# Moving the feed-forward bias products, and with them weight loads, scratch stores, a spare PSUM bank and the order of the last outputs, in a two-layer kernel

**Profiler page.** The page is one execution under the profiler, slowest core; times in us unless marked ns, Lnnn a source line. Parts: engine busy times, 40 slices in busy tenths (PEclk is TensorE's granted clock), DMA queues, the critical chain, the costliest instruction groups (busy, mean ns, idle before and its releaser), DMA issues.

```text
span 1545.0 us, 31140 instructions
## 1 busy us (share of the span) xinstructions
PE 1302.2 (84%) x9368; PEld 886.1 (57%) x9368; DVE 1268.3 (82%) x4138; ACT 1227.9 (79%) x3366; POOL 943.4 (61%) x1472
## 2 busy tenths in 40 slices
PE   6888888787888657799489999999999999999986
PEld 4555656465666534343156666666666666666665
DVE  3267988889796898378779999999999999999985
ACT  2356879788796978577478988989989999999985
POOL 0226464544646463057788778778778777787762
PEclk9989999999898967799789999999999999999998
DMA  3348586776768697269601101111101111011233
GB/s 112 108 165 297 202 312 206 270 254 233 268 214 296 226 356 262 69 174 298 249 22 34 44 12 44 44 44 34 41 15 45 44 42 36 16 40 44 68 97 109
DMA packets 152391, 210.31 MB, mean 136 GB/s; under 512 B 68256, under 2 KB 105504, under 8 KB 152096
## 3 DMA queue, kind: packets, MB, share of 16 engines
q0 software_dynamic: 36864, 134.76, 25.0%
q1 hardware_dynamic: 114240, 70.93, 16.5%
q10 hardware_dynamic: 1120, 2.64, 0.4%
HBM read 168.97 MB, written 26.74 MB: 127 GB/s over the span
## 4 chain that ended last, share of the span: by engine, by line
PE 25%; ACT 17%; issue 6%; DVE 2%; POOL 1%; DMA 0%; SPq 0%; ACTq 0%; DVEq 0%; POOLq 0%
ACT lo_s_ps L1779 5%; PE lo_h_ps L1593 4%; PE lo_qk_ps L1487 4%; PE lo_s_ps L1545 3%; PE lo_o_ps L1583 2%; ACT L1868 2%; ACT prepared_then_rounds L1839 2%; ACT prepared_then_rounds L1793 2%; PE lo_ft_ps L1565 2%; ACT lo_sq L1761 2%; PE lo_v_ps L1493 2%; PE lo_h_ps L1605 1%; PE lo_s_ps L1532 1%; ACT prepared_then_rounds L1787 1%; PE lo_o_ps L1515 1%
## 5 line engine op out<-in xcount | busy, mean ns | idle before, releaser
L343 POOL DMA_INDIRECT wide<-in_table,l_idx x128 | 129.4, 1011 | 218.4 <-DVE l_idx L825 134.1
L1779 ACT ACTIVATE lo_s_ps<-lo_s_ps,lo_nmx,lo_rn 128x128 f32<-128x128 f32 x504 | 219.3, 440 | 2.1 <-DVE lo_nmx L2093 1.7
L343 POOL DMA_INDIRECT l_rows<-in_table,l_idx x128 | 125.2, 978 | 90.8 <-DVE l_idx L832 54.5
L1968 POOL TENSOR_TENSOR lo_de_kS<-lo_de_S,lo_de_ops 128x384 f32<-128x384 f32 x128 | 155.4, 1214 | 10.0
L448 PE MATMUL l_S<-pre,l_AT 128*128 128x144 f32 (+3 forms) x832 | 133.4, 314 | 25.9 <-ACT l_AT L657 25.8
L783 DVE CUSTOM_DVE_ANT_0 wide<-wide,xn_tok 128x128 f32<-128x128 f32 x512 | 148.9, 355 | 6.2 <-DMA wide<-in_table,l_idx 5.3
L666 ACT ACTIVATE wide<-wide,l_act 128x128 f32<-128x128 f32 x512 | 153.1, 387 | 1.0
L666 ACT ACTIVATE l_rows<-l_rows,l_act 128x128 f32<-128x128 f32 x512 | 153.1, 387 | 1.0
L448 PEld LDWEIGHTS l_S<-pre,l_AT 128*128 128x128 f32 (+2 forms) x832 | 121.0, 214 | 54.1 <-ACT l_AT L657 39.8
L783 DVE CUSTOM_DVE_ANT_0 l_rows<-l_rows,xn_tok 128x128 f32<-128x128 f32 x512 | 149.8, 355 | 2.0 <-issue 1.8
L424 PE MATMUL l_log<-l_xT,top_in 128*128 128x512 f32 (+1 forms) x192 | 116.3, 699 | 19.1 <-ACT l_AT L657 13.5
(11 more groups left out here) (328 smaller groups left out, 3655.9 us busy)
## 6 DMA issues: line engine op xcount, KB each, us to landing
lo_VE<-lo_V SPq DMA_DIRECT2D x64, 128.0 KB, 3.0
scratch_ops<-prepared_then_rounds SPq DMA_DIRECT2D x4, 1792.0 KB, 7.2
lo_de_ops<-scratch_ops SPq DMA_DIRECT2D x16, 448.0 KB, 4.1
lo_de_qo<-scratch_qo SPq DMA_DIRECT2D x16, 256.0 KB, 4.6
scratch_qo<-prepared_then_rounds SPq DMA_DIRECT2D x7, 512.0 KB, 8.4
x_tok<-in_x SPq DMA_DIRECT2D x8, 256.0 KB, 5.2
wide<-in_table,l_idx POOLq DMA_INDIRECT x128
l_rows<-in_table,l_idx POOLq DMA_INDIRECT x128
```

What stands on the lines that cost most here:

```text
L343: pool.indirect_dma_start(rows[L][:, r % SLOTS, p, :], None, a[f"table{L}"], bass.IndirectOffsetOnAxis(ap=at[:, p:p + 1], axis=0)).then_in ...
L1779: ins = act.activation(here, here, ACT.Exp, scale=rn[:, v % 2, j, 2 * k + e:2 * k + e + 1], bias=nmx[:, j, e, k:k + 1], accum_out=sums[:, ...
L1968: link(pool.tensor_tensor(kS[:], both, by_key(n, U0, 3), ALU.mult))
```

**Starting point.**

| | before |
|---|---|
| median of 3 runs | 1546.48 us (1541.81 to 1546.84) |
| time of the profiled execution | 1546.84 us |
| span of its profile | 1545.0 us |
| PE busy | 1302.2 us (84%) |
| DVE busy | 1268.3 us (82%) |
| ACT busy | 1227.9 us (79%) |
| POOL busy | 943.4 us (61%) |
| mean granted TensorE clock | 0.936 of full speed |

**Task.**

```python
x = L0_attn_x
xn = _layernorm(x, axis=-1)
s = _L0_attn_ref(xn, ...)
g = _silu(_L0_ffn_ref(xn, ...))          # four trees, the path of each token is followed
x = x + s * g
xn = _layernorm(x, axis=-1)
s = _L1_attn_ref(xn, ...)                # gated delta rule, gate = silu(hidden @ Wg.T)
g = _silu(_L1_ffn_ref(xn, ...))          # two blocks of _layer
x = x + s * g

def _layer(x, wqkv, qs, ksc, wo, lg, lb, w1, b1, w2, b2):
    h = shift_token(x)
    q, k, v = jnp.split(h @ wqkv, 3, axis=-1)     # then to heads
    q, k = rotary_xpos(l2norm(q) * qs, l2norm(k) * ksc)
    x = x + local_attention(q, k, v) @ wo          # windows of 64, heads merged
    h = shift_token(x)
    h = (h - mu) / jnp.sqrt(var + 1e-05) * lg + lb
    h = h @ w1 + b1
    a, g = jnp.split(h, 2, axis=-1)
    x = x + (a * gelu(g)) @ w2 + b2
    return x
```

**Change tried.**

- The twelve matmuls that give `lb @ w1` and the two additions to `b1` leave the end of `layer0_phase` and go to the end of `prepare_phase`, behind its last gate matmul; `b1` gets a tensor of its own instead of a place in `wide`.
- SyncE starts the load of the weights into `wide` without waiting for the last level-5 gather.
- The last two stores of gates, and the last store of `ow`, are issued by SyncE instead of ScalarE.
- The memset of `hT`'s first column moves from the start of `prepare_phase` to the start of `local_phase`, and TensorE waits for GpSimd's memsets there before its first matmul.
- The second half of unit 0 is projected into `qk_ps` like all others, and no more into `s_ps`.
- At the end, part 7 is multiplied, added and stored before the pieces of `y_last`; the piece of three comes before the piece of one, and each of the two is stored by two DMAs.

```diff
@@ -308,7 +307,6 @@
             sp.wait_ge(spread[4].sem, spread[4].after(NT - 1))
-            sp.wait_ge(got[5][(NT - 1) % SLOTS].sem, got[5][(NT - 1) % SLOTS].after((NT - 1) // SLOTS))
             for k in WEIGHTS:
...
@@ -488,17 +486,6 @@
                 ins.then_inc(f_turned.sem, 1)
-
-            def bias():
-                pe.wait_ge(weights_in, 16 * len(WEIGHTS))
-                pe.wait_ge(acc_read.sem, acc_read.after(NG - 2))
-                for L_ in range(LAYERS):
-                    for side in (0, 1):
-                        for k, (at, wd) in enumerate(HCH):
-                            c, n = COLS["lnb1"] + L_, 6 * L_ + 3 * side + k
-                            ins = pe.matmul(acc[NG % 2][0:wd, 0, n:n + 1], m["w1"][:, L_, side * HID + at:side * HID + at + wd],
-                                            m["cols"][:, c:c + 1], start=True, stop=True)
-                ins.then_inc(multiplied.sem, 1)
 
...
@@ -539,8 +526,6 @@
                     z(h)
-                if g == NG + 4:
-                    bias()
                 if on(g - 5):
...
@@ -929,12 +914,6 @@
 
-            dve.wait_ge(multiplied.sem, 1)
-            for wd, ks in ((P, (0, 1)), (HCH[2][1], (2,))):
-                chunks = lambda ap: ap.rearrange("p (a k) -> p a k", k=3)[0:wd, :, ks[0]:ks[-1] + 1]
-                dve.tensor_tensor(chunks(m["b1"]), chunks(acc[NG % 2][:, 0, 0:6 * LAYERS]),
-                                  chunks(m["cols"][:, COLS["b1"]:COLS["b1"] + 6 * LAYERS]), ALU.add)
-
 
...
@@ -973,6 +952,7 @@
         ctx.used += [z_stored.sem, x_stored.sem]
+        multiplied = st("bias_multiplied")
         gated, gate_silued, gate_stored = st("gated"), st("gate_silued"), m["gate_stored"]
...
@@ -1016,13 +996,13 @@
 
-            def keep(c, both=True):
+            def keep(c):
                 sp.wait_ge(dve_done.sem, dve_done.after(2 * c + 1))
...
                 sp.dma_start(rows, ops[:, c % 2].rearrange("p (s n) x -> p s (n x)", n=CB // 2)).then_inc(kept[c % 2].sem, 16)
-                for k, z in enumerate((qt, ow) if both else (qt,)):
+                for k, z in enumerate((qt, ow)):
                     sp.dma_start(scr["qo"][c, :, k], z[:, c % 2].rearrange("p n i g d -> p (n i g d)")).then_inc(kept[c % 2].sem, 16)
...
@@ -1050,7 +1030,9 @@
                 keep_gate(g)
-            keep(T // CT - 1, False)
+            keep(T // CT - 1)
+            for g in range(NG - 2, NG):
+                keep_gate(g)
             sp.wait_ge(late.sem, 16 * len(m["late"]))
...
@@ -1069,6 +1051,15 @@
                 pe.matmul(bank[g % 3][:], m["WgT"][:], m["xT_pad"][:, g * SG:(g + 1) * SG, TAPS - 1:], start=True, stop=True).then_inc(gated.sem, 1)
+            pe.wait_ge(gate_silued.sem, gate_silued.after(6))
+            for L_ in range(LAYERS):
+                for side in (0, 1):
+                    for k, (at, wd) in enumerate(HCH):
+                        s = COLS["lnb1"] + L_
+                        n = 6 * L_ + 3 * side + k
+                        ins = pe.matmul(bank[0][0:wd, n:n + 1], m["w1"][:, L_, side * HID + at:side * HID + at + wd],
+                                        m["cols"][:, s:s + 1], start=True, stop=True)
+            ins.then_inc(multiplied.sem, 1)
 
...
@@ -1114,14 +1105,6 @@
                 act.activation(gate_buf[g], bank[g % 3][:], ACT.Silu).then_inc(gate_silued.sem, 1)
-
-            def keep_gate(g):
-                act.wait_ge(gate_silued.sem, gate_silued.after(g))
-                act.dma_start(scr["gate"][2 * g:2 * g + 2].rearrange("b r t -> r b t"), gate_buf[g].rearrange("p (b t) -> p b t", t=T)).then_inc(gate_stored.sem, 16)
-
-            def keep_answers(c):
-                act.wait_ge(pool_done.sem, pool_done.after(2 * c + 1))
-                act.dma_start(scr["qo"][c, :, 1], ow[:, c % 2].rearrange("p n i g d -> p (n i g d)")).then_inc(kept[c % 2].sem, 16)
 
...
@@ -1165,9 +1148,6 @@
                     silu_gate(k)
-            for g in range(NG - 2, NG):
-                keep_gate(g)
-            keep_answers(T // CT - 1)
 
...
@@ -1175,9 +1155,6 @@
             pool.memset(lnhd[:], -0.5 * math.log(HD)).then_inc(lnhd_set.sem, 1)
-            pool.wait_ge(lnhd_set.sem, 1)
-            pool.memset(m["hT"][64:P, :, 0:1], 0.0).then_inc(lnhd_set.sem, 1)
-            pool.wait_ge(lnhd_set.sem, 2)
             pool.wait_ge(gates_ready.sem, 1)
...
@@ -1287,6 +1264,11 @@
                 dve.wait_ge(dve_done.sem, dve_done.after(n))
+            dve.wait_ge(multiplied.sem, 1)
+            for wd, ks in ((P, (0, 1)), (HCH[2][1], (2,))):
+                pick = lambda ap: ap.rearrange("p (a k) -> p a k", k=3)[0:wd, :, ks[0]:ks[-1] + 1]
+                dve.tensor_tensor(pick(m["b1"][:]), pick(bank[0][:, 0:6 * LAYERS]),
+                                  pick(m["cols"][:, COLS["b1"]:COLS["b1"] + 6 * LAYERS]), ALU.add)
 
...
@@ -1354,7 +1336,6 @@
         LAST = U - 1
-        qk_of = lambda u, i: s_ps if (u, i) == (0, 1) else qk_ps
         qk_bank = lambda k: o_ps if k == 2 else ft_ps
...
@@ -1466,25 +1447,25 @@
             sp.wait_ge(last_ready.sem, last_ready.after(0))
-            sp.dma_start(rows(out)[:, NT - 2:NT, :], y_last[:, :, 3, :]).then_inc(y_stored.sem, 16)
-            sp.wait_ge(last_ready.sem, last_ready.after(1))
-            for h in (0, 1):
-                sp.dma_start(rows(out)[:, NT - 8 + h:NT - 2:2, :], y_last[:, h, 0:3, :]).then_inc(y_stored.sem, 16)
-            sp.wait_ge(last_ready.sem, last_ready.after(2))
             sp.dma_start(rows(out)[:, tiles(7), :], by_tile(u_buf(7))).then_inc(y_stored.sem, 16)
-            sp.wait_ge(y_stored.sem, y_stored.after(8))
+            for k, s0, s1 in ((1, 0, 3), (2, 3, 4)):
+                sp.wait_ge(last_ready.sem, last_ready.after(k))
+                for h in (0, 1):
+                    sp.dma_start(rows(out)[:, NT - 8 + 2 * s0 + h:NT - 8 + 2 * s1:2, :], y_last[:, h, s0:s1, :]).then_inc(y_stored.sem, 16)
+            sp.wait_ge(y_stored.sem, y_stored.after(9))
 
...
         def _(pe):
+            pe.wait_ge(consts.sem, 1)
             def project(u, i):
...
                 n = 2 * u + i
-                if n >= 2:
-                    pe.wait_ge(parts.sem, n if n > 2 else 1)
+                if n:
+                    pe.wait_ge(parts.sem, n)
                 at = slice(i * P, (i + 1) * P)
                 for k in (0, 1):
-                    ins = pe.matmul(qk_of(u, i)[:, k, :], hT[:, u % 2, at], m["wqkv"][:, u // B, k * INNER:(k + 1) * INNER], start=True, stop=True)
+                    ins = pe.matmul(qk_ps[:, k, :], hT[:, u % 2, at], m["wqkv"][:, u // B, k * INNER:(k + 1) * INNER], start=True, stop=True)
                 ins.then_inc(qk_full.sem, 1)
...
@@ -1519,8 +1500,6 @@
                 pe.wait_ge(k_kept.sem, k_kept.after(v, j + 1))
-                if (v, j) == (0, 0):
-                    pe.wait_ge(parts.sem, parts.after(0))
                 if (v, j) == (LAST, 1):
...
@@ -1594,8 +1573,6 @@
             def center(w):
-                if w == 0:
-                    pe.wait_ge(consts.sem, 1)
                 pe.wait_ge(y1_ready.sem, y1_ready.after(w))
...
@@ -1951,6 +1928,9 @@
             chd = Chain(ctx, nc, pool, "de_pool", 0)
+            cleared = st("pool_cleared")
+            pool.memset(hT[64:P, :, 0:1], 0.0).then_inc(cleared.sem, 1)
+            pool.wait_ge(cleared.sem, 1)
             pool.memset(S[:, 0], 0.0)
...
@@ -2076,13 +2056,13 @@
                 dve.wait_ge(crossed.sem, crossed.after(u, i + 1))
-                dve.tensor_tensor(heads_of(u, i), heads_of(u, i), rot(u, i, 0, 0, DH), ALU.mult).then_inc(rotated.sem, 1)
+                dve.tensor_tensor(heads, heads, rot(u, i, 0, 0, DH), ALU.mult).then_inc(rotated.sem, 1)
 
...
                     dve.wait_ge(f2_full.sem, f2_full.after(u - 1, 2 * i + 2))
-                dve.tensor_tensor(c1[:, i, :], flat(qk_of(u, i)[:]), c2[:], ALU.add).then_inc(parts.sem, 1)
+                dve.tensor_tensor(c1[:, i, :], flat(qk_ps[:]), c2[:], ALU.add).then_inc(parts.sem, 1)
 
...
@@ -2236,12 +2216,12 @@
             output(LAST)
+            multiply(7)
+            add_x(7)
             multiply_last(0, 3, 4)
+            add_last(0, 3, 1)
             multiply_last(3, 4, 5)
             add_last(3, 4, 2)
-            multiply(7)
-            add_last(0, 3, 2)
-            add_x(7)
 
...
@@ -2249,6 +2229,7 @@
         m2["tab"] = m["tab"].rearrange("p (l a c t j) -> p l a c t j", l=LAYERS, a=2, c=2, t=2)
+        m2["b1"] = ctx.enter_context(nc.sbuf_tensor("b1_local", [P, 6 * LAYERS], F32))
         m2["ident16"] = ctx.enter_context(nc.sbuf_tensor("ident16", [P, P], BF16))
...
@@ -2382,7 +2363,7 @@
 WEIGHTS = [k for k in SHAPES2 if k not in ONCE2]
-WIDE = dict({k: SHAPES2[k] for k in WEIGHTS}, qT=[P, 2, HEADS // 2, T], kT=[P, 2, HEADS // 2, T], tab=[P, LAYERS * 2 * 2 * 2 * DH], b1=[P, 6 * LAYERS])
+WIDE = dict({k: SHAPES2[k] for k in WEIGHTS}, qT=[P, 2, HEADS // 2, T], kT=[P, 2, HEADS // 2, T], tab=[P, LAYERS * 2 * 2 * 2 * DH])
```

(7 more changed lines are left out.)

**Estimate beforehand.** Phases run in turn, so a seam delay is paid in full unless the next phase has slack: 2.5 + 2.3 + 0.4 + 3.5 + 1.3 = 10.0 us on 1546.5, so 1556.5; 1556 us expected, between 1548.5 and 1564.

**Effect.** Slower: a run takes 0.91% more time than it did.

| | before | after |
|---|---|---|
| median, same chip | 1544.29 us (1541.81 to 1546.84, 4 runs) | 1557.90 us (1556.31 to 1561.40, 4 runs) |
| ratio | | 1.0091, 95% interval 1.0061 to 1.0120 |
| profiled execution, its span | 1546.84 us, 1545.0 us | 1542.85 us, 1541.0 us |
| its mean granted TensorE clock | 0.936 | 0.938 |

A forecast was written before the change was run, and what follows sets the result against it.

The forecast's parts named there:

- the weights' term: End of first phase: weights issued nine microseconds earlier share DMA engines with last level-5 gathers, delaying last tile 0 to 6 us; 2.5 taken.
- the stores' term: Seam before the last phase: three more issues moved from ScalarE to SyncE, at 0.75 us each, add 2.3 us.
- wait for the memsets: First round of the last phase: TensorE waits for GpSimd's memsets, 0.4 us.
- no spare bank: First round of last phase: second half of first query-key product waits for the sum ending at 759.29; 3.5 us on the chain.
- order of the end: Kernel end: two small VectorE operations and one more output issue stand behind the later three-quarter piece; 1.3 us.
- bias products moved: Both seams: removing twelve bias products from the first saves nothing visible; at the second they end near 748, inside SyncE's issues.
- The strongest way to no change: Gathers lose nothing to weights, first rounds' slack swallows 3.9 us; leaves 3.6 us, 1550 us; chance within 0.3%: 0.14.

**Why the prediction was right, and where its terms were off.**

The changed kernel took 1557.90 us where 1556 was forecast, 13.6 us more than before where the forecast had 10.0. The direction and the range held, and so did the mechanism of four of the five terms; of these the weights' term was less than half of what it should have been and the stores' term 0.6 us too small. At the end of the kernel one part of the mechanism was missed, the landing of the last store, and the term was 1.0 us too large, which made up for a third of the error in the weights' term. The main cause is the weight load that no longer waits for the last gather: that line alone made the kernel 0.55% slower (8.4 us), and with it put back the changed kernel was 0.46% slower than before instead of 0.91%. The other half is the seam before the last phase, 2.9 us longer because SyncE issues three more stores there, and the first round of the last phase, 4.2 us longer mainly because its second product waits for the only bank.

| part | forecast | what the traces show |
|---|---|---|
| weights among the last gathers | 2.5 us | end of the first phase 4.4 us later (that line alone) and 6.7 us later (whole change) |
| three more issues on SyncE | 2.3 us | seam of 6.62 to 6.90 us instead of 3.29 to 4.11: 2.9 us |
| wait for the memsets | 0.4 us | 0.5 us |
| no spare bank | 3.5 us | 3.6 us in the first round, 3.1 us of it left at the last unit |
| order of the end | 1.3 us | 0.3 us |
| bias products moved | 0 | 0: their additions end before SyncE's last issue |

- **The weights.** The prediction said that they would go out 9 us earlier, into the last level-5 gathers, and delay the last tile by 0 to 6 us, and took 2.5. The first half is what the profile shows: issued at 578.38, with level 4 spread at 578.36. The 2.5 was picked within its range without a working from the bytes, and it was mis-sized: 4.4 and 6.7 us. From the end of that spreading to the last gather's landing it took 9.3 us with the weights late (mean of five traces) and 15.2 and 18.3 us with all of them early, so 5.9 and 9.0 us; in the kernel before VectorE had about 1.1 us in hand (it took up the rows at 608.71, and they had landed by 607.63), and the rest came out as 4.96 and 7.63 us of idle time. What should have been written is the price by bytes. While both loads ran, the DMA engines moved 359 GB/s in the changed kernel (4.67 MB in 13 us) and 390 GB/s with that one line alone (5.07 MB). At these rates the weights' 3.52 MB take 9.8 and 9.0 us, an estimate; measured were 9.0 and 5.9. The trace with 5.9 had fewer bytes of gathers left (2.78 MB against 3.16, both from about a microsecond before the spreading's end), which may make up part of that gap. With only 1.57 MB early the landing moved by 4.4 us, with 4.0 to 4.4 us by the same rates. The Trainium skill, page "DMA: Bandwidth & Descriptors", section "Queues, rings and completion order", says that each DMA engine takes turns between the queues for which it has work, packet by packet. The trace agrees in that both were served side by side, with 48.7% of the engines for the gathers' queue and 47.8% for the weights' in the 13 us from 577 on; the turn by packets it doesn't show. Issuing the load from another engine didn't let it go behind the gathers, it gave it half the DMA engines. By the whole-kernel timing this part is worth 7 to 8.4 us, by the two traces 4.4 and 6.7; the interval of the timing with that line alone (0.35 to 0.76% of 1531.8, so 5.4 to 11.6 us) holds the larger and leaves the smaller just outside, whose trace is that of the fastest of ten executions.
- **The stores.** Three more issues were priced at 0.75 us each from a row of six gate stores. In the changed kernel the two gate stores took 2.60 us, so 1.30 us for one, and two stores of `qo` took 1.76 us where the single one of before took 1.23. With the stores moved alone the time from GpSimd's last operation to the start of the last phase was 6.73 us, where five traces with the old stores have 3.81 in the mean (3.29 to 4.11). The term was too small by 0.6 us.
- **The first round.** "It waits for the sum" is what the chain shows, and the 3.5 us were 3.6: with this part alone the operation behind the reductions came 14.53 us into the phase instead of 10.9, the last phase took 799.63 us instead of 795.0 (mean of four), and the kernel was 0.26% (0.04 to 0.47%) slower. Of the 3.6 us, 3.1 were left when the last unit's squares started, 734.30 us into the phase instead of 731.20. The strongest way to no change, that slack in the first rounds would swallow this, was wrong: it took back 0.5 us.
- **The end.** From TensorE's last product for the y_last pieces to the end of the span it is 10.31 to 10.43 us in the traces with the old order and 10.64 to 10.69 with the new one. The last issue does end 1.1 us later, near the 1.3 forecast (6.40 us instead of 5.27 behind that product). But the store that is last then lands faster: 4.28 us from its issue to the end of the span for half of the small piece, where part 7's store of 256 KB needed 5.04; the DMA's own time to landing was 1.9 and 2.7 us. The prediction counted the issues and left out the landing.
- **The memsets and the bias products.** TensorE's wait for the memsets was forecast at 0.4 us and showed as 0.5 us in the first round. The bias products cost nothing in their old place, as forecast (from the end of the level-4 spreading to the second phase it is 40.2 and 40.3 us without them, 40.1 to 41.4 with them, where the weights are late), and nothing in the new one as long as SyncE's issues last longer than they do. With the weights' wait, the three stores and the spare bank as before, so that only the bias products, the memset and the order of the end were changed, the kernel took 1.0002 (0.9972 to 1.0033) of the time of before.

The terms from the traces add up to 5.5 (mean of 4.4 and 6.7) + 2.9 + 0.5 + 3.6 + 0.3 = 12.8 us, against 13.6 measured with an interval of 9.4 to 18.5 us. One thing stays open: why the first phase, with the same instructions, reaches the same point at 576.93 us in one trace and 598.55 in another. It was not tried, and it is larger than any part of this change. The traces show that most of it arises early: SyncE's first store of x is issued at 184.35 to 199.41 us, which is 15 of the 21.6 us. They also show that the four traces that reach the point at 576.93 to 584.64 us had a granted clock of 0.97 between 100 and 150 us, and the four at 589.68 to 598.55 us had 0.88 to 0.93; which of the two brings about the other is not known.

**What to carry to other kernels.**

A load that nothing waits for is not free to start early: if the DMA engines are busy with what the path waits for, it takes its bytes over their rate from that path, so price it by bytes, and keep the wait that holds it behind the last transfer that matters. At a seam between phases count the issues of the queue that ends last, at the price that they have in that very place, and give the surplus to an engine that ends earlier. A delay in the start-up of a pipeline that waits on a single buffer was paid once and nearly in full here, so a bank that is idle only there is worth using.

**What was not expected of the hardware.**

- The same instructions took the first phase from 576.93 to 598.55 us to one point in eight traces, and the kernel before measured 1531.8 us on one chip and 1543.9 and 1544.3 in the two other comparisons (from 1524.09 to 1537.83 in 25 runs on the first). With ten executions of a kernel against 19 or 25 of before the intervals were 0.17 to 0.31% to either side, so parts of a few microseconds had to be read from seams in a trace.
- One gate store cost SyncE 1.28 to 1.30 us to issue as the last of the seam, and 0.75 to 0.81 as one of six a few microseconds earlier. One store of `qo` cost it 0.79 to 1.30 us in the same place in five traces. What makes an issue dearer was not found.
- The span ended 4.22 to 4.28 us after the kernel's last store was issued when that store had 64 KB, and 5.04 to 5.19 us with 256 KB.
